# Scores moved ahead of a token product, and a layer norm's output made on GpSimd from mean and power

## The chip, the core and the metric

One core of a Trainium2 chip runs the whole program in one launch. The metric is the device time of that launch in microseconds (us). The engines are TensorE (PE, with its weight loads as PEld), VectorE (DVE), ScalarE (ACT), GpSimd (POOL) and SyncE (SP, whose queue issues most DMAs). Each works through its own queue in order; semaphores join them.

## What is computed

An input of 32 sequences x 750 frames x 8 channels becomes 92 patches of 16 frames for each sequence. Each patch (128 numbers) is multiplied with the token weight, which gives 92 tokens of 128 features. Then one gated attention block and one quantised feed-forward product follow, each behind a layer norm and with a residual:

```python
h = tok(x)                                  # 92 tokens x 128 for each of 32 sequences
xn = layernorm(h); xn = xn / rms(xn) * g
act = silu(xn @ uv_w.T + uv_b)              # u (256), v (256), base (128)
q, k = rope(base * gamma + beta)
kernel = square(relu((q @ k.T + bias) / sqrt(128)))
h = h + layernorm(h) + (u * (kernel @ v)) @ o_w.T + o_b
y = layernorm(h)
scale = 448 / max(abs(y))                   # one maximum over all tokens
h = h + fp8(y * scale) @ fp8(w) * (...)
```

The maximum over all tokens parts the program in two: no product of the feed-forward part can start before the last group's second layer norm.

## The kernel before

The 32 sequences are cut into 8 groups of 4 (368 tokens, handled as three tiles of 128 rows, of which the last overlaps). The loop over steps k, from -3 to 8, is written out by hand for each engine as a function `step(k)`, so the order of each queue is the order of its lines. In one step an engine works on several groups at different stages. TensorE's step k holds, in this order:

1. the base product of group k+1 (rope's input; `base_product`, L314 to L316),
2. the token product of group k+3 (L425, with the bias in L430),
3. the scores of group k (`scores`, L346),
4. the value product of group k+1 (L443 and again L314 to L316),
5. the transposes of group k+2's normed tokens (L460),
6. the product of kernel and values of group k (L475),
7. the two u products of group k+1, and the output product of group k (L499, L504),
8. the transposes of group k-1's second norm (`transpose_output`, L368).

In step 0 the token product comes ahead of the base product. The token product has no group left from step 5 on.

The scores of group k share the PSUM bank `so_ps` with the output product of group k-1. VectorE's `join` (L861) reads that bank, adds it to `h2` and counts `h2_ready`; `scores` waits for that (groups 5 to 7 use another bank and wait for `res_ready`). Both also wait for the rotated q and k (`rope_ready`).

VectorE's step k holds: join of k-1; gains of the first norm of k+2; statistics of the second norm of k-1; the bias addition to the scores of k (`scores_with_bias`, L927); means and variances of the second norm (`mv2`, `powin2`, L881); statistics of the token product of k+3 (L948); the cosine part of q's rotation of k+1 (L844); means of the first norm; `second_offset` of k-1 (L886: nmr = -mean x power); `first_variances` of k+3 (L962 to L966, three instructions with a wait between them); the gate (L836); the cosine part of k's rotation (L844); the other gate; `low_bits` (L972); the sine parts, `rotate_rest` (L852); the maximum over the second norm, `largest` (L901).

GpSimd's step k holds: cosine products of k+1 (`pcos`, L707); `second_powers` of k-1 (power -0.5, L725); sine products of k+1 (`psin`, L716, which need `bswp`, a copy by DMA with halves swapped); `second_output` of k-1 (`yn` = h2 x power + nmr, three tiles, L732), which waits for VectorE's nmr; `first_powers` of k+3 (L745). `rotate_rest` on VectorE waits for psin.

The last group's second norm is made at the end: its offset on VectorE (L886), two tiles on VectorE (L892), the third on ScalarE (L668), then the maximum (L1047).

Of the kernel before, what the change touches and what calls it, by code (L numbers as in the profile page):

```python
# [55 lines left out]
def build(nc, patches, tok_w, uv_t, o_t, ffn_w, cols, rows, bias_t, consts, out):  # L56
    ctx = ExitStack()
    with ctx:
# [49 lines left out]

        bn1, bn2 = sb("bn1", [128, NT, 6]), sb("bn2", [128, NT, 6])
        mv1 = [sb(f"mv1{p}", [128, NT, 2]) for p in (0, 1)]  # L110
        mv2 = sb("mv2", [128, NT, 2])
        guard = sb("guard", [128, NT])
        powin1 = [sb(f"powin1{p}", [128, 2 * NT]) for p in (0, 1)]
        powin2 = sb("powin2", [128, NT])
        rr1 = [sb(f"rr1{p}", [128, 2 * NT]) for p in (0, 1)]
# [27 lines left out]
        def sems(*names):  # L143
# [21 lines left out]
        cos_ready, p_ready, pow0_ready, pow1_ready, pow2_ready, yn_ready = sems(  # L165
            "cos_ready", "p_ready", "pow0_ready", "pow1_ready", "pow2_ready", "yn_ready")

        raw1, mean1, guard1, powin1_ready, gain_ready, scale_ready, resid_ready, low_ready = sems(
            "raw1", "mean1", "guard1", "powin1_ready", "gain_ready", "scale_ready", "resid_ready", "low_ready")
        half_ready, rope_ready, relu_ready, sum_ready, kern_ready, prod_ready = sems(  # L170
            "half_ready", "rope_ready", "relu_ready", "sum_ready", "kern_ready", "prod_ready")
        h2_ready, raw2, mean2, powin2_ready, offset2_ready, amax_ready = sems(
# [131 lines left out]
        def _(pe):  # L304
# [99 lines left out]
            def step(k):  # L404
# [3 lines left out]
                if g.last():  # L408


                    pe.wait_ge(wswp_ready, 1)
                    pe.wait_ge(res_ready, g.n)
                    split_product(scores_bank(g)[:, 0:T], (wswp[:, 0, :], wswp[:, 1, :]),
                                  (xnTh[g.par][:, :], xnTl[g.par][:, :]), True, True).then_inc(swp_ready, 1)
                g = k + 3
                if g.there():

# [13 lines left out]
                       start=False, stop=True).then_inc(h_ready, 1)  # L431
                if k.n == 0:
                    base_product(k + 1)
                if not k.last():
                    scores(k)
                g = k + 1
                if g.there():
# [115 lines left out]
        def _(act):  # L553
# [49 lines left out]
            def step(k):  # L603
                g = k + 1
                if g.there():
                    if g.c == 0:
                        act.wait_ge(col_in, 16)
                    wait(act, p_ready, g.n - 1)
                    silu(g, 0, base[g.par][:, :], ring[g.c % 2][:, 0:T], bias=col[:, C_BBASE:C_BBASE + 1])
                if g.last():  # L610
                    act.wait_ge(swp_ready, 1)
                    run(bswp[g.par][:, :], scores_bank(g)[:, 0:T], ACT.Silu,
                        bias=col[:, C_BBASES:C_BBASES + 1]).then_inc(swp_silu, 1)
                    transposed_output(k + -2)
                g = k + 2
                if g.there():

                    wait(act, scale_ready, g.n + 1)
                    wait(act, xt_ready, g.n - 1)
                    for j in range(NT):  # L620
                        last = run(xn[g.par][:, j, :], h_ps[g.par][:, j * D:(j + 1) * D], ACT.Identity,  # L621
                                   scale=rxg[:, j:j + 1], bias=nmrx[:, j:j + 1])
                    last.then_inc(xn_ready, 1)
                if not k.last():
                    scores_squared(k)
                g = k + 1
                if g.there():
                    wait(act, kv_ready, 2 * (g.n - 1))
                    for half in range(2):
                        silu(g, 1 + half, vv[g.par][:, 2 * half:2 * half + 2, :],  # L630
                             ring[(g.c + 1 + half) % 2][0:S, :].rearrange("p (b e) -> p b e", b=2))
                if isinstance(k.n, int) and k.n == LOOP_TO:
                    swap_weights()
                g = k + 2
                if g.there():

                    wait(act, xt_ready, g.n + 1)
                    run(xnTh[g.par][:, :], tr_ps[:, 0:T], ACT.Copy).then_inc(xnT_ready, 1)
                if k.n == -1:
                    kept_residual(k + 2)  # L640
                g = k + 1
                if g.last():
                    scores_squared(g)
                if g.there():
                    wait(act, prod_ready, 2 * (g.n - 1))
                    for c in range(2):
                        silu(g, 3 + c, uT[g.par][:, c, :], ring[(g.c + 3 + c) % 2][:, 0:T],
                             bias=col[:, C_BU0 + c:C_BU0 + c + 1])
                if k.n < G - 1:
                    magnitudes(k + -2)  # L650
                if k.n != -1:
                    kept_residual(k + 2)
                g = k + -1
                if k.last():

                    wait(act, offset2_ready, g.n + 1)
                    for j in range(1, NT):
                        last = run(yn[g.par][:, j, :], h2[:, (g.n * NT + j) * D:(g.n * NT + j + 1) * D], ACT.Identity,
                                   scale=rr2[g.par][:, j:j + 1], bias=nmr2[g.par][:, j:j + 1])
                    last.then_inc(yn_ready, 1)  # L660
                if not (k + 2).last() and not k.last():
                    transposed_output(k + -1)

            def step_past_last():

                wait(act, offset2_ready, G)
                p = (G - 1) % 2
                run(yn[p][:, NT - 1, :], h2[:, (G * NT - 1) * D:G * NT * D], ACT.Identity,  # L668
                    scale=rr2[p][:, NT - 1:NT], bias=nmr2[p][:, NT - 1:NT]).then_inc(yn_rest_ready, 1)
# [23 lines left out]
        def _(pool):  # L693
# [33 lines left out]
            def second_output(g):  # L727

                if g.there():
                    wait_apart(pool, offset2_ready, g.n + 1, con_in, 16)  # L730
                    for j in range(NT):
                        last = nc.gpsimd.tensor_scalar(yn[g.par][:, j, :], h2[:, (g.n * NT + j) * D:(g.n * NT + j + 1) * D],  # L732
                                                       rr2[g.par][:, j:j + 1], nmr2[g.par][:, j:j + 1], ALU.mult, ALU.add)
                    last.then_inc(yn_ready, 1)

            def first_powers(g):
# [10 lines left out]
            def step(k):  # L747
                cosines(k + 1)
                if (k + 1).last():
                    sines(k + 1)  # L750
                    second_powers(k + -1)
                else:
                    second_powers(k + -1)
                    sines(k + 1)
                if k.there() and not k.last():
                    second_output(k + -1)
                if k.last():
                    g = k + -1
                    pool.wait_ge(offset2_ready, g.n + 1)
                    nc.gpsimd.tensor_scalar(yn[g.par][:, 0, :], h2[:, g.n * NT * D:(g.n * NT + 1) * D],  # L760
                                            rr2[g.par][:, 0:1], nmr2[g.par][:, 0:1], ALU.mult, ALU.add).then_inc(yn_part_ready, 1)
                first_powers(k + 3)

            steps(pool, step)
# [3 lines left out]
        def _(dve):  # L768
# [101 lines left out]

            def second_means(g):
                if g.there():
                    wait_apart(dve, raw2, g.n + 1, con_in, 16)
                    for j in range(NT):
                        last = v.bn_aggr(mv2[:, j, :], bn2[:, j, :])
                    last.then_inc(mean2, 1)

            def second_variances(g):
                if g.there():
                    wait(dve, mean2, g.n + 1)  # L880
                    v.tensor_scalar(powin2[:, :], mv2[:, :, 1], EPS, None, ALU.add).then_inc(powin2_ready, 1)  # L881

            def second_offset(g):
                if g.there():
                    wait(dve, pow2_ready, g.n + 1)
                    v.scalar_tensor_tensor(nmr2[g.par][:, :], mv2[:, :, 0], -1.0, rr2[g.par][:, :],  # L886
                                           ALU.mult, ALU.mult).then_inc(offset2_ready, 1)
                    if not (g + 1).there():

                        wait(dve, offset2_ready, g.n + 1)  # L890
                        for j in range(NT - 1):
                            last = v.tensor_scalar(yn[g.par][:, j, :], h2[:, (g.n * NT + j) * D:(g.n * NT + j + 1) * D],  # L892
                                                   rr2[g.par][:, j:j + 1], nmr2[g.par][:, j:j + 1], ALU.mult, ALU.add)
                        last.then_inc(yn_ready, 1)

            def largest(g):
# [61 lines left out]
            def first_variances(g):  # L958

                if g.there():  # L960
                    wait(dve, mean1, g.n + 1)
                    v.tensor_scalar(guard[:, :], mv1[g.par][:, :, 1], EPS * EPS, EPS * EPS * EPS,  # L962
                                    ALU.mult, ALU.add).then_inc(guard1, 1)
                    v.tensor_scalar(powin1[g.par][:, 0:NT], mv1[g.par][:, :, 1], EPS, None, ALU.add)
                    wait(dve, guard1, g.n + 1)
                    v.tensor_tensor(powin1[g.par][:, NT:], mv1[g.par][:, :, 1], guard[:, :], ALU.max).then_inc(powin1_ready, 1)  # L966

            def low_bits(g):

# [5 lines left out]
            def step(k):  # L975
# [17 lines left out]
                first_statistics(k + 3)  # L993
                rotate(k + 1, 0)
                first_means(k + 3)
                second_offset(k + -1)
                first_variances(k + 3)
                if k.n == -2:

# [15 lines left out]
            def last_steps():  # L1015
# [1 line left out]
                k = Group(0, G - 1)  # L1017
                gate(k + -1, 1)
                scores_with_bias(k)
                second_offset(k + -2)  # L1020
                scale_weight()
                quantise_weight()
                largest(k + -2)
# [118 lines left out]
```

## Time and profile before

| | us |
|---|---|
| three runs | 103.0, 103.47, 104.37 |
| median | 103.47 |
| the profiled execution, whole | 102.75 |
| its span, first to last instruction | 101.0 |
| TensorE busy in it | 91.2 (90%) |
| VectorE busy | 82.4 (82%) |
| ScalarE busy | 63.6 (63%) |
| GpSimd busy | 45.2 (45%) |

The profile is of one execution; its rows give start and duration in us from the start of the span, and in brackets the idle time of the engine ahead of the instruction with what released it. Durations of one engine can overlap at the ends, as its instructions are pipelined, and the ends of matmuls are modelled. The granted TensorE clock is 0.995 of full speed in the mean.

### The profile page before, as it was taken

What the parts mean: (1) busy time and instruction counts of PE and PEld (TensorE: products, weight loads), DVE (VectorE), ACT (ScalarE), POOL (GpSimd) and SP (SyncE); (2) the same over time, 40 slices, a digit from 0 to 9 for tenths busy, and PEclk for the clock granted to TensorE, in tenths of its full rate; (3) what the DMA queues carried; (4) which work ended last, traced back from release to release, by engine and by line L of the source; (5) the groups of instructions that cost most, each with busy time, mean ns of one, the idle gap of its engine ahead of it and who ended that gap; (6) DMA issues with size and microseconds to landing.
All of it is one profiled execution on the core that took longest, in us unless ns stands there. A gap on an engine that the chain in (4) does not pass through costs nothing. (4 is left out here: it accounts for less than half of the span.)

```text
span 101.0 us, 2064 instructions
## 1 busy us (share of the span) xinstructions
PE 91.2 (90%) x676; PEld 81.4 (81%) x676; DVE 82.4 (82%) x299; ACT 63.6 (63%) x148; POOL 45.2 (45%) x59
## 2 busy tenths in 40 slices
PE   5963997999999999999999999999999999947870
PEld 2541696999999999999999999999899986546650
DVE  4599468669789969987996999579999988799950
ACT  3504689694883978597397859968836325535530
POOL 1085437436169438916953891890717043000000
PEclk9999999999999999999999999999999999999998
DMA  2950023050050014005101100300000000003485
GB/s 61 317 161 0 0 57 92 10 148 1 0 123 27 0 47 112 0 0 120 36 3 37 38 0 0 75 6 0 3 0 0 6 0 3 0 0 104 129 230 134
DMA packets 6492, 5.25 MB, mean 52 GB/s; under 512 B 849, under 2 KB 6353, under 8 KB 6482
## 3 DMA queue, kind: packets, MB, share of 16 engines
q1 hardware_dynamic: 6064, 4.93, 18.4%
q10 hardware_dynamic: 418, 0.20, 0.7%
q8 instruction: 5, 0.08, 0.3%
q14 instruction: 5, 0.04, 0.1%
HBM read 2.30 MB, written 1.51 MB: 38 GB/s over the span
## 5 line engine op out<-in xcount | busy, mean ns | idle before, releaser
L707 POOL TENSOR_TENSOR pcos<-base,con 128x368 f32<-128x368 f32 x8 | 7.8, 973 | 17.5 <-ACT base L565 17.5
L475 PE MATMUL bank<-kern,vv 92*128 92x92 f32 x128 | 15.6, 275 | 0.0
L475 PEld LDWEIGHTS bank<-kern,vv 92*128 92x128 f32 x128 | 14.9, 192 | 0.4 <-issue 0.2
L565 ACT ACTIVATE uT<-bank,col 128x368 f32<-128x368 f32 x16 | 8.2, 563 | 8.4 <-PE bank L316 8.4
L725 POOL TENSOR_TENSOR rr<-powin,expo 128x3 f32<-128x3 f32 x8 | 7.2, 902 | 10.0 <-DVE powin L881 9.9
L621 ACT ACTIVATE xn<-bank,nmrx,rxg 128x128 f32<-128x128 f32 x24 | 9.2, 458 | 3.6 <-DVE nmrx L942 3.6
L504 PE MATMUL bank<-wo,prod 128*128 128x128 f32 x84 | 10.5, 275 | 0.0
L504 PEld LDWEIGHTS bank<-wo,prod 128*128 128x128 f32 x84 | 10.3, 191 | 0.0
L836 DVE SCALAR_TENSOR_TENSOR prod<-bank,uT 128x368 f32<-128x368 f32 x16 | 8.4, 532 | 1.8 <-PE bank L475 1.8
L732 POOL TENSOR_SCALAR yn<-h,rr,nmr 128x128 f32<-128x128 f32 x18 | 9.3, 531 | 1.1 <-DVE nmr L886 0.6
L745 POOL TENSOR_TENSOR rr<-powin,expo 128x6 f32<-128x6 f32 x7 | 9.2, 1319 | 1.2 <-DVE powin L966 1.2
L716 POOL TENSOR_TENSOR psin<-bswp,con 128x368 f32<-128x368 f32 x8 | 8.0, 994 | 3.8 <-DMA bswp<-base 3.8
L587 ACT ACTIVATE h<-bank,nmra,ra 128x128 f32<-128x128 f32 x24 | 9.2, 462 | 0.0
L314 PE MATMUL bank<-xnTh,wuvh 128*128 128x368 f32 x24 | 9.2, 383 | 0.0
L316 PE MATMUL bank<-wuvl,xnTh 128*92 128x256 f32 x32 | 9.0, 280 | 0.0
L425 PEld LDWEIGHTS bank<-wtok,xT 128*128 128x128 f32 x48 | 6.5, 202 | 3.0 <-DMA xT<-patches 1.0
L314 PE MATMUL bank<-wuvh,xnTh 128*92 128x256 f32 x32 | 9.0, 280 | 0.0
L315 PE MATMUL bank<-wuvh,xnTl 128*92 128x256 f32 x32 | 9.0, 280 | 0.0
L565 ACT ACTIVATE vv<-bank 92x512 f32<-92x512 f32 x16 | 8.6, 580 | 0.4 <-PE bank L316 0.3
L534 PE MATMUL bank<-wout,yq 128*128 128x128 f32 x48 | 6.7, 285 | 2.4 <-DVE yq L1072 2.3
L534 PEld LDWEIGHTS bank<-wout,yq 128*128 128x128 f32 x48 | 5.7, 191 | 3.8 <-DVE yq L1072 1.9
L425 PE MATMUL bank<-wtok,xT 128*128 128x128 f32 x48 | 7.4, 293 | 1.4 <-DMA xT<-patches 0.8
(122 smaller groups left out, 235.9 us busy)
## 6 DMA issues: line engine op xcount, KB each, us to landing
xT<-patches SPq DMA_DIRECT2D x8, 184.0 KB, 2.6
bswp<-base SPq DMA_DIRECT2D x14, 92.0 KB, 2.1
out<-h SPq DMA_DIRECT2D x7, 128.0 KB, 1.9
wuv<-uv_t SPq DMA_DIRECT2D x1, 320.0 KB, 3.1
out<-h SPq DMA_DIRECT2D x1, 224.0 KB, 2.6
out<-h SPq DMA_DIRECT2D x2, 112.0 KB, 2.3
con<-consts SPq DMA_DIRECT2D x1, 156.0 KB, 3.6
wo<-o_t SPq DMA_DIRECT2D x1, 128.0 KB, 3.3
```

Source lines behind the costliest of these rows:

```text
L314: mm(to, w[0], x[0], start=first, stop=False)
L315: mm(to, w[1], x[0], start=False, stop=False)
L316: return mm(to, w[0], x[1], start=False, stop=last)
L425: mm(ps[:, j * D:(j + 1) * D], xT[g.par][:, t0:t0 + 128], wtok[:, :], start=(j == 0), stop=False)
L475: last = mm(per_batch(kv_ps[c], b), vv[g.par][:, b, c * 128:(c + 1) * 128], per_batch(kern[g.par], b), start=True, stop=True)
L504: last = mm(so_ps[:, j * D:(j + 1) * D], prod[g.par][:, c, t0:t0 + 128], wo[:, c, :], start=False, stop=(j == NT - 1 and c == 1))
L534: return mm(bank_[:, lo:lo + D], yq[q][:, t0:t0 + 128], wout[:, :], start=False, stop=stop)
L565: run(to, src, ACT.Silu, **kw).then_inc(silu_done, 1)
L587: last = run(h2[:, bass.ds(g.n * (NT * D) + j * D, D)], h_ps[g.par][:, j * D:(j + 1) * D], ACT.Identity, scale=ra1[g.par][:, j:j + 1], bia ...
L621: last = run(xn[g.par][:, j, :], h_ps[g.par][:, j * D:(j + 1) * D], ACT.Identity, scale=rxg[:, j:j + 1], bias=nmrx[:, j:j + 1])
L732: last = nc.gpsimd.tensor_scalar(yn[g.par][:, j, :], h2[:, (g.n * NT + j) * D:(g.n * NT + j + 1) * D], rr2[g.par][:, j:j + 1], nmr2[g.par] ...
L745: nc.gpsimd.tensor_tensor(rr1[g.par][:, :], powin1[g.par][:, :], expo[:, :], ALU.pow).then_inc(pow1_ready, 1)
```

## The change

Six things, in the order of the diff:

- The second norm's mean and variance, `mv2`, gets two buffers; the buffer `guard` goes.
- TensorE: in steps 1 to 6 the scores of k stand ahead of the token product of k+3. Step 0 stays as it was.
- GpSimd makes yn as (h2 - mean) x power, in place of h2 x power + nmr. It waits for the mean and for its own power, and for the earlier readers of the buffer, and no longer for VectorE's nmr. It stands behind `second_powers` and ahead of the sine products.
- VectorE makes nmr only for the last two groups, where ScalarE uses it. Its own two tiles of the last group take mean and power too, without the wait for nmr.
- VectorE's second means wait for yn of two groups before, and the second variances for the power of the group before.
- The guard of the first norm's variance is one maximum with a constant, in place of a product, a sum and a maximum with their wait.

```diff
-        mv2 = sb("mv2", [128, NT, 2])
-        guard = sb("guard", [128, NT])
+        mv2 = [sb(f"mv2{p}", [128, NT, 2]) for p in (0, 1)]
...
@@ TensorE, step(k): behind the base product of k+1
+                if k.n != 0 and not k.last():
+                    scores(k)
                 g = k + 3
                 if g.there():
...
                 if k.n == 0:
                     base_product(k + 1)
-                if not k.last():
+                if k.n == 0:
                     scores(k)
...
@@ ScalarE: yn of group 6, and of group 7's last tile
-                    wait(act, offset2_ready, g.n + 1)
+                    act.wait_ge(offset2_ready, 1)
...
-                wait(act, offset2_ready, G)
+                act.wait_ge(offset2_ready, 2)
...
@@ GpSimd, second_output(g)
-                    wait_apart(pool, offset2_ready, g.n + 1, con_in, 16)
+                    wait(pool, mean2, g.n + 1)
+                    wait(pool, pow2_ready, g.n + 1)
+                    wait(pool, amax_ready, g.n - 1)
+                    wait(pool, yt_ready, g.n - 1)
                     for j in range(NT):
                         last = nc.gpsimd.tensor_scalar(yn[g.par][:, j, :], h2[...],
-                                                       rr2[g.par][:, j:j + 1], nmr2[g.par][:, j:j + 1], ALU.mult, ALU.add)
+                                                       mv2[g.par][:, j, 0:1], rr2[g.par][:, j:j + 1], ALU.subtract, ALU.mult)
...
@@ GpSimd, step(k)
                 if (k + 1).last():
                     sines(k + 1)
-                    second_powers(k + -1)
-                else:
-                    second_powers(k + -1)
-                    sines(k + 1)
+                second_powers(k + -1)
                 if k.there() and not k.last():
                     second_output(k + -1)
+                if not (k + 1).last():
+                    sines(k + 1)
                 if k.last():
                     g = k + -1
-                    pool.wait_ge(offset2_ready, g.n + 1)
+                    pool.wait_ge(mean2, g.n + 1)
+                    pool.wait_ge(pow2_ready, g.n + 1)
...
@@ VectorE
             def second_means(g):
                 if g.there():
-                    wait_apart(dve, raw2, g.n + 1, con_in, 16)
+                    wait(dve, yn_ready, g.n - 1)
+                    wait(dve, raw2, g.n + 1)
...
             def second_variances(g):
                 if g.there():
                     wait(dve, mean2, g.n + 1)
-                    v.tensor_scalar(powin2[:, :], mv2[:, :, 1], EPS, None, ALU.add).then_inc(powin2_ready, 1)
+                    wait(dve, pow2_ready, g.n)
+                    v.tensor_scalar(powin2[:, :], mv2[g.par][:, :, 1], EPS, None, ALU.add).then_inc(powin2_ready, 1)
...
             def second_offset(g):
...
                     if not (g + 1).there():
 
-                        wait(dve, offset2_ready, g.n + 1)
                         for j in range(NT - 1):
...
-                                                   rr2[g.par][:, j:j + 1], nmr2[g.par][:, j:j + 1], ALU.mult, ALU.add)
+                                                   mv2[g.par][:, j, 0:1], rr2[g.par][:, j:j + 1], ALU.subtract, ALU.mult)
...
             def first_variances(g):
                     wait(dve, mean1, g.n + 1)
-                    v.tensor_scalar(guard[:, :], mv1[g.par][:, :, 1], EPS * EPS, EPS * EPS * EPS,
-                                    ALU.mult, ALU.add).then_inc(guard1, 1)
-                    v.tensor_scalar(powin1[g.par][:, 0:NT], mv1[g.par][:, :, 1], EPS, None, ALU.add)
-                    wait(dve, guard1, g.n + 1)
-                    v.tensor_tensor(powin1[g.par][:, NT:], mv1[g.par][:, :, 1], guard[:, :], ALU.max).then_inc(powin1_ready, 1)
+                    v.tensor_scalar(powin1[g.par][:, NT:], mv1[g.par][:, :, 1], EPS * EPS * EPS, None, ALU.max)
+                    v.tensor_scalar(powin1[g.par][:, 0:NT], mv1[g.par][:, :, 1], EPS, None, ALU.add).then_inc(powin1_ready, 1)
...
@@ VectorE, step(k) and last_steps()
                 first_means(k + 3)
-                second_offset(k + -1)
                 first_variances(k + 3)
...
-                second_offset(k + -2)
```

## Rows read from the trace of the kernel before

**Rows 1.** Engines' busy time in two of four loop periods (busy us, instructions, granted clock).
```profile
26.41:35.28 8.87, 8.87 (x74) 8.71 (x74) 8.31 (x33) 6.35 (x15) 5.68 (x7) 1.00 0.18 43
...
53.02:61.88 8.86, 8.86 (x74) 8.61 (x74) 7.99 (x33) 6.78 (x17) 5.68 (x7) 1.00 0.09 21
```

**Rows 2.** TensorE in order of time, steps 1 and 2: start, duration, line.
```profile
24.57 1.50 PE L504 MATMUL bank<-wo,prod 128*128 128x128 f32 x12
...
26.41 0.83 PE L425 MATMUL bank<-wtok,xT 128*128 128x128 f32 x6
...
33.11 1.50 PE L504 MATMUL bank<-wo,prod 128*128 128x128 f32 x12
34.44 0.49 PE L368 MATMUL bank<-con,yn 128*128 128x128 f32 x3
...
35.28 0.83 PE L425 MATMUL bank<-wtok,xT 128*128 128x128 f32 x6
...
36.13 0.81 PE L346 MATMUL bank<-qT,kT 128*92 128x92 f32 x8
```

**Rows 3.** VectorE in order of time, steps 0 to 2; in brackets the idle time before.
```profile
26.17 0.56 DVE L861 TENSOR_TENSOR h<-bank,h 128x384 f32<-128x384 f32 x1 [0.47 <-PE bank L504]
...
34.76 0.54 DVE L861 TENSOR_TENSOR h<-bank,h 128x384 f32<-128x384 f32 x1
...
37.05 0.54 DVE L927 TENSOR_TENSOR ssum<-bank,biasT 92x368 f32<-92x368 f32 x1 [0.82 <-PE bank L346]
...
39.24 0.70 DVE L886 SCALAR_TENSOR_TENSOR nmr<-mv,rr 128x3 f32<-128x3 f32 x1
...
40.16 0.53 DVE L836 SCALAR_TENSOR_TENSOR prod<-bank,uT 128x368 f32<-128x368 f32 x1
40.61 0.71 DVE L844 SCALAR_TENSOR_TENSOR kT<-pcos,col,tk 128x368 f32<-128x368 f32 x1
...
43.62 0.54 DVE L861 TENSOR_TENSOR h<-bank,h 128x384 f32<-128x384 f32 x1
```

**Rows 4.** GpSimd in order of time: step 2, and one output in step 6.
```profile
36.19 0.97 POOL L707 TENSOR_TENSOR pcos<-base,con 128x368 f32<-128x368 f32 x1 [2.12 <-ACT base L565]
38.09 0.85 POOL L725 TENSOR_TENSOR rr<-powin,expo 128x3 f32<-128x3 f32 x1 [0.93 <-DVE powin L881]
38.91 1.01 POOL L716 TENSOR_TENSOR psin<-bswp,con 128x368 f32<-128x368 f32 x1
40.05 1.59 POOL L732 TENSOR_SCALAR yn<-h,rr,nmr 128x128 f32<-128x128 f32 x3
...
76.78 1.40 POOL L732 TENSOR_SCALAR yn<-h,rr,nmr 128x128 f32<-128x128 f32 x3 [0.60 <-DVE nmr L886]
```

**Rows 5.** VectorE in order of time at the start: three of the first group's instructions.
```profile
6.23 0.49 DVE L962 TENSOR_SCALAR guard<-mv 128x3 f32<-128x3 f32 x1
...
6.75 0.16 DVE L966 TENSOR_TENSOR powin<-mv,guard 128x3 f32<-128x3 f32 x1
6.83 0.26 DVE L798 TENSOR_SCALAR tq<-con,col 128x92 f32<-128x92 f32 x1
```

**Rows 6.** VectorE in order of time in steps 5 and 6.
```profile
67.14 0.58 DVE L844 SCALAR_TENSOR_TENSOR kT<-pcos,col,tk 128x368 f32<-128x368 f32 x1
...
71.48 0.54 DVE L927 TENSOR_TENSOR ssum<-bank,biasT 92x368 f32<-92x368 f32 x1 [0.20 <-PE bank L346]
71.98 1.30 DVE L844 SCALAR_TENSOR_TENSOR qT<-pcos,col,tq 128x368 f32<-128x368 f32 x1
```

**Rows 7.** VectorE in order of time at the last group's second layer norm.
```profile
84.58 0.16 DVE L886 SCALAR_TENSOR_TENSOR nmr<-mv,rr 128x3 f32<-128x3 f32 x1
84.78 0.60 DVE L892 TENSOR_SCALAR yn<-h,rr,nmr 128x128 f32<-128x128 f32 x2
85.47 0.55 DVE L1047 TENSOR_REDUCE xmag<-yn 128x1 f32<-128x385 f32 x1
```

**Rows 8.** ScalarE at the same place.
```profile
84.78 0.49 ACT L668 ACTIVATE yn<-h,nmr,rr 128x128 f32<-128x128 f32 x1 [1.01 <-DVE nmr L886]
```

More of the change, by code:

```diff
@@ L166, in build @@
             "cos_ready", "p_ready", "pow0_ready", "pow1_ready", "pow2_ready", "yn_ready")
-        raw1, mean1, guard1, powin1_ready, gain_ready, scale_ready, resid_ready, low_ready = sems(
-            "raw1", "mean1", "guard1", "powin1_ready", "gain_ready", "scale_ready", "resid_ready", "low_ready")
+        raw1, mean1, powin1_ready, gain_ready, scale_ready, resid_ready, low_ready = sems(
+            "raw1", "mean1", "powin1_ready", "gain_ready", "scale_ready", "resid_ready", "low_ready")
         half_ready, rope_ready, relu_ready, sum_ready, kern_ready, prod_ready = sems(
@@ L750, in step @@
                     sines(k + 1)
-                    second_powers(k + -1)
-                else:
-                    second_powers(k + -1)
-                    sines(k + 1)
+                second_powers(k + -1)
                 if k.there() and not k.last():
                     second_output(k + -1)
+                if not (k + 1).last():
+                    sines(k + 1)
                 if k.last():
                     g = k + -1
-                    pool.wait_ge(offset2_ready, g.n + 1)
+                    pool.wait_ge(mean2, g.n + 1)
+                    pool.wait_ge(pow2_ready, g.n + 1)
+                    pool.wait_ge(amax_ready, g.n - 1)
+                    pool.wait_ge(yt_ready, g.n - 1)
                     nc.gpsimd.tensor_scalar(yn[g.par][:, 0, :], h2[:, g.n * NT * D:(g.n * NT + 1) * D],
-                                            rr2[g.par][:, 0:1], nmr2[g.par][:, 0:1], ALU.mult, ALU.add).then_inc(yn_part_ready, 1)
+                                            mv2[g.par][:, 0, 0:1], rr2[g.par][:, 0:1], ALU.subtract, ALU.mult).then_inc(yn_part_ready, 1)
                 first_powers(k + 3)
@@ L872, in second_means @@
                 if g.there():
-                    wait_apart(dve, raw2, g.n + 1, con_in, 16)
+                    wait(dve, yn_ready, g.n - 1)
+                    wait(dve, raw2, g.n + 1)
                     for j in range(NT):
-                        last = v.bn_aggr(mv2[:, j, :], bn2[:, j, :])
+                        last = v.bn_aggr(mv2[g.par][:, j, :], bn2[:, j, :])
                     last.then_inc(mean2, 1)
@@ L885, in second_offset @@
                     wait(dve, pow2_ready, g.n + 1)
-                    v.scalar_tensor_tensor(nmr2[g.par][:, :], mv2[:, :, 0], -1.0, rr2[g.par][:, :],
+                    v.scalar_tensor_tensor(nmr2[g.par][:, :], mv2[g.par][:, :, 0], -1.0, rr2[g.par][:, :],
                                            ALU.mult, ALU.mult).then_inc(offset2_ready, 1)
                     if not (g + 1).there():
-                        wait(dve, offset2_ready, g.n + 1)
                         for j in range(NT - 1):
                             last = v.tensor_scalar(yn[g.par][:, j, :], h2[:, (g.n * NT + j) * D:(g.n * NT + j + 1) * D],
-                                                   rr2[g.par][:, j:j + 1], nmr2[g.par][:, j:j + 1], ALU.mult, ALU.add)
+                                                   mv2[g.par][:, j, 0:1], rr2[g.par][:, j:j + 1], ALU.subtract, ALU.mult)
                         last.then_inc(yn_ready, 1)
```

## The prediction

> **What bounds the kernel now.** I read three views in this order. First the busy time by engine, cut at the starts of the token products, so that each stretch is one loop period [rows 1]. The reader is to see that TensorE's busy time is the whole of each of the four stretches (8.87 of 8.87 us in the first, 8.86 of 8.86 us in the last) at the full granted clock, while VectorE has 8.0 to 8.3 us, ScalarE under 7 and GpSimd under 6. Then TensorE alone in order of time [rows 2]: no row from step 1 to step 5 carries a note of idle time; the next product always stands behind the last. So in steps 1 to 4 the period is TensorE's own work, and an instruction taken from another engine there gains nothing. Third, the other engines in order of time, to see by how much each is early [rows 3, 4]: VectorE stands idle 0.82 us each period ahead of the bias addition, until the scores come [rows 3]. That idle time costs nothing, since TensorE has work meanwhile.
>
> Hence the question for every edit: does it put a wait on TensorE (which costs), or does it shorten the start or the end, where TensorE waits for others (which gains)?
>
> **Part 1: the scores ahead of the token product, in steps 1 to 4.** In steps 5 and 6 there is no token product left, and step 0 keeps its order, so four steps change. TensorE's work is the same. What changes is when the scores' own wait is looked at. Scores of group k wait for the join of group k-1 (h2_ready), because both use one PSUM bank. Behind this wait now stand the token product, the value product and all the rest of TensorE's queue.
>
> Step 1: the output product of group 0 starts at 24.57 and lasts 1.50, so ends at 26.07 [rows 2]; the join starts at 26.17 behind 0.47 us of idle time, so it is bound by that product, with 0.10 for the handing over, and ends at 26.73 [rows 3]. With 0.10 again for the way back (an estimate: the same gap in the other direction) the scores can start at 26.83. TensorE comes to them at 26.41, where now the token product starts [rows 2]. A wait of **0.42 us**; bounds 0.37 to 0.47, from 0.05 either side in the handing over.
>
> Steps 2 to 4: here the three transposes lie between output product and base product, so TensorE is later. In step 2 the output product ends at 33.11 + 1.50 = 34.61, the join could start at 34.71 (it starts at 34.76, behind the rest of VectorE's queue), lasts 0.54, and the scores could start at 34.71 + 0.54 + 0.10 = 35.35; TensorE is there at 35.28 [rows 2, 3]. So 0.07 us if VectorE is free in time. Whether it is, depends on part 2.
>
> **Part 2: GpSimd's order, and VectorE's without the offset.** VectorE loses nmr in each of steps 1 to 5: 0.70 us as measured, though it has 3 elements a partition; the last group's, with the same form, takes 0.16 [rows 3, 7]. The long one starts at 39.24 and ends at 39.94, and GpSimd's sine product runs from 38.91 to 39.92 [rows 4]: two-input instructions wait for each other's end. The first rotation at 71.98 shows it too, 1.30 against 0.58 for the same shape [rows 6]. So the 0.70 is 0.16 of work and a wait for psin.
>
> The change takes nmr away but moves psin behind the three instructions of yn. I reckon from the start of the scores, which moves with the change. The second power starts 38.09 - 36.13 = 1.96 us after it and ends at 2.81 (the cosines end at 37.16, earlier, so they don't hold it) [rows 2, 4]. yn follows without a wait for VectorE and takes 1.40 alone or 1.59 beside a rotation: it ends at 4.2 to 4.4. psin takes 1.01 and ends at 5.2 to 5.4, or 5.3 to 5.5 with 0.10 for the waits that GpSimd now has between power and yn [rows 4]. The gate starts at 40.16, when the kernel-value product hands over, and kT's rotation 0.45 later [rows 3]; counted from the scores' new place (35.28, since the token product is now behind them) that is 4.88 and 5.33. So psin's end falls just on kT's start: kT is held by b = 0 to 0.17 us; I take **0.15**, the upper part, as GpSimd must also share with the query rotation before it.
>
> From kT's start to the next join are 43.62 - 40.61 = 3.01 us [rows 3]; with kT at 0.58 as when alone [rows 6] instead of 0.71, 2.88. The join then starts 5.33 + b + 2.88 = 8.21 + b after the scores, and lets go of the next scores at 8.21 + b + 0.54 + 0.10 = 8.85 + b. TensorE is there after one period of 8.86 [rows 1]. The wait in steps 2 to 4 is thus the larger of 0.07 and b: 0.15 each, **0.45 us** for the three. Bounds: 0.0 each (the join and TensorE meet) to 0.55 each (b = 0.5, GpSimd 0.35 later than reckoned). Where psin goes late, rotate_rest is next behind it; it starts 1.5 us after kT and so has cover. The powers of the first norm behind psin are wanted only in the next step.
>
> The idle 0.82 us of VectorE and nmr's 0.70 move to a place ahead of the gate, which waits for TensorE anyway; nothing is gained there.
>
> The Trainium skill (SBUF — State Buffer, section "Who interferes with whom") has a rule for these rows: a VectorE instruction with two SBUF inputs and a GpSimd instruction that reads SBUF take one shared port, and whichever starts second waits until the other has ended altogether. The trace agrees, with 0.70 and 1.30 us. By that rule kT could be held for nearly all of psin's 1.01 us, if psin started just ahead of it; that is the first rival below.
>
> **Part 3: steps 5 and 6.** The scores keep their place, but psin of the last but one group also comes after yn, near the rotation at 67.14 [rows 6]. A hold of b there moves the rest of VectorE's queue; ahead of the next bias addition lies 0.20 us of idle time [rows 6], so TensorE sees b - 0.20. I bound b by 0 and 0.6 and take 0.10 for the effect: bounds 0 and 0.4. Part of it is covered, since the next rotation waits for a psin anyway (the 1.30).
>
> **Part 4: the guard.** Three linked instructions become two independent ones, in every group. In the loop VectorE has time over: nothing. At the start the first group's chain counts. guard starts at 6.23 and the linked maximum at 6.75, and the next instruction, which is not linked, follows 0.08 later [rows 5]. The maximum's place and its link go: **-0.12** (bounds -0.20 and 0).
>
> **Part 5: the end.** The offsets of the last two groups stay, since ScalarE uses them. VectorE's two tiles of the last group no longer wait for the offset: nmr at 84.58, tiles at 84.78, a step of 0.20 where an unlinked one takes 0.08 [rows 5, 7]. ScalarE's third tile ends at 84.78 + 0.49 = 85.27 [rows 8], and the maximum starts at 85.47, so with its handing over of 0.10 it could start at 85.37; VectorE's own way gives 85.35. **-0.10 to -0.12**; I take -0.12 (bounds -0.20 and 0.05, the latter for the added wait on the second power ahead of the variance). GpSimd's earlier tile of group 6 gains nothing: the maximum of that group waits for ScalarE's tiles, which still wait for the offset.
>
> **Sum.** 0.42 + 0.45 + 0.10 - 0.12 - 0.12 = +0.73 us. The profiled execution took 102.75 us with a span of 101.0, so 103.5 for a like one. The median of the three runs is 0.72 above it (103.47, from 103.0 to 104.37), so **104.2 us** in their measure. About 2% (2.07 us) is what a measurement of this kernel can tell from no change, so this is within it.
>
> **Rivals.**
> 1. *psin falls fully on kT* (slower). If yn is held up by VectorE's two-input rotation and starts late, psin starts just ahead of kT and holds it for up to 1.0 us; the join goes late by as much, and the scores' wait, now in front of everything, takes it over in each of steps 2 to 4. For: the wait for a whole psin is in the trace twice, and my reckoning puts its end within 0.2 us of kT. Against: once kT is first, psin waits instead, with cover behind. Price 3 x 1.0 + 0.42 + 0.40 - 0.24 = +3.6: 107 us. It passes 2% from b about 0.55 on (0.42 + 1.65 + 0.25 - 0.24 = 2.08), which is GpSimd 0.4 us later than reckoned.
> 2. *The scores never wait* (not slower). The lighter VectorE brings the join early enough, and the first one's 0.42 is given back at the start. Only the ends are left: -0.24, 103.2 us. For: step 2 lacks just 0.07. Against: step 1's join is bound by TensorE's own product, with VectorE idle 0.47 ahead of it.
> 3. *The earlier scores shorten the period*, because the idle 0.82 ahead of the bias addition was the bound: 4 x 0.82 = 3.3 less, 100.2 us. For: it is VectorE's largest wait. Against: TensorE has no idle time for it to be taken from.
>
> **How the numbers follow.** Forecast 0.70, rival 1 0.12 (with b over 0.55), rival 2 0.14, rival 3 0.04. The bounds of the sum are 0.37 + 0 + 0 - 0.20 - 0.20 = 0.0 and 0.47 + 1.65 + 0.40 + 0.05 = +2.6; both ends at once in all terms are unlikely, so the upper side is cut to +2.2, 105.7. The lower side takes in rival 2 and goes to 103.0. Rival 1's most and rival 3 are left out. Faster by over 2%: 0.04 (rival 3). Slower by over 2%: rival 1 and a little of the forecast's upper end, 0.13. Within: 0.83.
>
> **What would show it.** TensorE idle at the scores (L346's successor) in step 1, about 0.4 us, released by VectorE's join; 0.0 to 0.3 in each of steps 2 to 4; periods of 8.9 to 9.2 us. VectorE's wait ahead of the bias addition small, and one ahead of the gate in its place. psin behind yn, ending near kT's start, and kT long if they meet. At the end 0.1 less from nmr to the maximum. Wrong it would be if the periods fall under 8.8 us (then TensorE wasn't the bound), or if kT takes over 1.1 us in the loop.

## The result and the profile after

The changed kernel takes **106.36 us** (median of six runs, 106.31 to 106.41) where the kernel before, on the same chip, takes 102.98: 1.0322 times as long, 95% interval 1.0299 to 1.0345. Forecast were 104.2 (103.0 to 105.7): the sign was right, the size was not, and the time lies above the range. The forecast stood on a median of 103.47 for before; from base to base, the change is +3.38 us where +0.73 was forecast. The profiled execution took 106.38 us with a span of 104.6, so 3.6 us more than the profiled one of before.

First the busy time by loop period, in the columns of [rows 1]; a period now runs from scores to scores.

```profile
26.83:36.50 9.67, 9.10 (x73) 8.63 (x73) 8.17 (x31) 7.10 (x16) 6.72 (x7) 1.00 0.17 39
...
55.81:64.80 8.99, 8.99 (x74) 8.74 (x75) 7.45 (x28) 6.52 (x16) 6.72 (x7) 1.00 0.09 21
```

The period is 9.67 us where it was 8.86, with TensorE busy for 9.10 of it: it now waits, at the full granted clock. GpSimd has 6.72 us where it had 5.68. TensorE in order of time says where it waits (answers to [rows 2]). The row of its weight loads shows the gap from the last load, 0.88 us; the period grew by 0.80:

```profile
26.83 0.89 PE L345 MATMUL bank<-qT,kT 128*92 128x92 f32 x8 [0.21 <-DVE h L867]
...
36.50 0.89 PE L345 MATMUL bank<-qT,kT 128*92 128x92 f32 x8 [0.57 <-DVE h L867]
...
68.01 1.99 PE L476 MATMUL bank<-kern,vv 92*128 92x92 f32 x16 [0.23 <-ACT kern L580]
```

```profile
36.50 0.73 PEld L345 LDWEIGHTS bank<-qT,kT 128*92 128x92 f32 x8 [0.88 <-DVE h L867]
```

In steps 1 to 4 each wait is at the scores, for VectorE's join. Measured by where TensorE came to the same place before, the scores start 0.42 us late in step 1 (26.83 against 26.41), 1.22 in step 2 (36.50 against 35.28), 2.04 in step 3, 2.79 in step 4. The scores of step 5 are 2.87 late, the kernel-value product of that step, which waits for ScalarE's kernel values, 3.18, and the maximum at the end 3.59 (89.06 against 85.47): 0.3 more in step 5 and 0.4 at the end.

Why the join is late is in VectorE's and GpSimd's rows (answers to [rows 3, 4]):

```profile
35.91 0.54 DVE L867 TENSOR_TENSOR h<-bank,h 128x384 f32<-128x384 f32 x1
...
41.45 0.54 DVE L842 SCALAR_TENSOR_TENSOR prod<-bank,uT 128x368 f32<-128x368 f32 x1 [1.35 <-PE bank L476]
41.91 1.35 DVE L850 SCALAR_TENSOR_TENSOR kT<-pcos,col,tk 128x368 f32<-128x368 f32 x1
...
45.57 0.54 DVE L867 TENSOR_TENSOR h<-bank,h 128x384 f32<-128x384 f32 x1
```

```profile
38.54 0.85 POOL L726 TENSOR_TENSOR rr<-powin,expo 128x3 f32<-128x3 f32 x1 [0.90 <-DVE powin L889]
39.57 2.36 POOL L736 TENSOR_SCALAR yn<-h,mv,rr 128x128 f32<-128x128 f32 x3 [0.18 <-POOL rr L726]
41.89 0.97 POOL L717 TENSOR_TENSOR psin<-bswp,con 128x368 f32<-128x368 f32 x1
```

The three tiles of yn take 2.36 us, not 1.40 to 1.59. So psin starts at 41.89, 0.02 ahead of kT's rotation at 41.91, and the rotation takes 1.35 where it takes 0.58 alone: it is held for most of psin's length (0.77 of 0.97). VectorE idles 1.35 ahead of the gate, so it had time enough, only not behind it.

### The profile page after: what moved, and what is told of

Same layout as the page of the kernel before. It is cut to its first block and busy times, and to the rows that moved or that the text cites. A ratio compares the mean times of both kernels' runs of the same rounds, so it can differ in the third digit from the quotient of the medians.

```text
span 104.6 us, 2075 instructions
## 1 busy us (share of the span) xinstructions
PE 92.8 (89%) x676; PEld 81.5 (78%) x676; DVE 82.2 (79%) x285; ACT 65.0 (62%) x148; POOL 51.4 (49%) x59
## 5 line engine op out<-in xcount | busy, mean ns | idle before, releaser
L736 POOL TENSOR_SCALAR yn<-h,mv,rr 128x128 f32<-128x128 f32 x18 | 14.1, 798 | 1.0 <-POOL rr L726 1.0
L749 POOL TENSOR_TENSOR rr<-powin,expo 128x6 f32<-128x6 f32 x7 | 10.6, 1507 | 1.0 <-DVE powin L970 1.0
L566 ACT ACTIVATE vv<-bank 92x512 f32<-92x512 f32 x16 | 9.1, 588 | 2.3 <-PE bank L315 2.2
L345 PE MATMUL bank<-qT,kT 128*92 128x92 f32 x64 | 6.8, 250 | 1.8 <-DVE h L867 1.8
```

Source lines behind the costliest of these rows:

```text
L566: run(to, src, ACT.Silu, **kw).then_inc(silu_done, 1)
L749: nc.gpsimd.tensor_tensor(rr1[g.par][:, :], powin1[g.par][:, :], expo[:, :], ALU.pow).then_inc(pow1_ready, 1)
```

## Experiments

Ratios are to the kernel before, measured beside each run (102.98 to 103.03 us). In the diffs, a minus line is that of the changed kernel unless the text says otherwise.

**1. yn by multiply and add.** The values of yn differ (h2 x power + mean).

```diff
-  mv2[g.par][:, j, 0:1], rr2[g.par][:, j:j + 1], ALU.subtract, ALU.mult)
+  rr2[g.par][:, j:j + 1], mv2[g.par][:, j, 0:1], ALU.mult, ALU.add)
```

> GpSimd's yn is made by multiply and add from the same two operands (power and mean) in the same place, so the values of yn differ from the reference's and nothing else does. Theory A (the form costs: subtract-multiply takes 0.80 us a tile where multiply-add took 0.45, which puts psin on the key rotation, makes the join late and so the scores): tiles back at 0.45 to 0.55, psin 0.8 to 0.9 earlier, key rotation at 0.6 to 0.75, TensorE's wait at the scores 0.4 in step 1 and 0.07 to 0.2 in steps 2 to 4, in all 103.3 to 104.0 us. Theory B (GpSimd's order alone costs, yn ahead of psin whatever its form): key rotation stays near 1.3, 105.5 to 106.4 us. Theory C (the second operand, a strided mean, is what makes the tile slow): tiles stay at 0.80 and the time at 106.4.

Measured: 103.91 us, 1.0086 (1.0070 to 1.0103), 2.45 less than the changed kernel by one pair of operations on GpSimd. GpSimd, VectorE and the weight loads:

```profile
38.93 1.31 POOL L736 TENSOR_SCALAR yn<-h,rr,mv 128x128 f32<-128x128 f32 x3 [0.18 <-POOL rr L726]
40.21 0.96 POOL L717 TENSOR_TENSOR psin<-bswp,con 128x368 f32<-128x368 f32 x1
```

```profile
41.27 0.59 DVE L850 SCALAR_TENSOR_TENSOR kT<-pcos,col,tk 128x368 f32<-128x368 f32 x1
```

```profile
35.86 0.73 PEld L345 LDWEIGHTS bank<-qT,kT 128*92 128x92 f32 x8 [0.19 <-DVE h L867]
```

Theory A. psin ends at 41.17, 0.10 ahead of kT, as the forecast's sum had it to within 0.2, and the rotation takes 0.59, although yn still stands ahead of psin; so theory B falls. The strided mean is an operand here too, so theory C falls.

**2. The scores back behind the token product.** The first two lines of the diff's TensorE part go; `scores(k)` stands in its old place.

> The changed kernel with the scores back behind the token product in all steps. Theory A (a late join costs only where the scores stand in front of other work): yn stays at 2.36 and the key rotation at 1.3, but the token product covers the late join; periods 8.85 to 8.95, in all 103.2 to 103.9 us. Theory D (the held rotation itself costs, through the gate and the value products behind it): periods stay over 9.3, 105 us or more.

Measured: 103.69 us, 1.0076 (1.0050 to 1.0103). The time is as theory A said, but one of its steps is not: the rotation isn't held.

```profile
40.63 0.59 DVE L848 SCALAR_TENSOR_TENSOR kT<-pcos,col,tk 128x368 f32<-128x368 f32 x1
...
42.86 0.60 DVE L856 SCALAR_TENSOR_TENSOR qT<-psin,col,qT 128x368 f32<-128x368 f32 x1 [0.74 <-POOL psin L715]
...
44.36 0.55 DVE L865 TENSOR_TENSOR h<-bank,h 128x384 f32<-128x384 f32 x1
```

```profile
39.18 2.72 POOL L734 TENSOR_SCALAR yn<-h,mv,rr 128x128 f32<-128x128 f32 x3 [0.18 <-POOL rr L724]
41.86 0.97 POOL L715 TENSOR_TENSOR psin<-bswp,con 128x368 f32<-128x368 f32 x1
```

```profile
65.29 1.99 PE L474 MATMUL bank<-kern,vv 92*128 92x92 f32 x16 [0.29 <-ACT kern L578]
```

With the scores later, the power is later too, and kT comes while yn runs: it slips in between two tiles, and yn takes 2.72. Now psin is so late that the sine parts wait 0.74 for it, and the join starts at 44.36, 0.74 later than before [rows 3]. Yet the periods are 8.85 to 8.9 us, since the scores come at 45.06, when this join is just over: **a join that comes this late costs nothing behind the token product.** Theory D isn't tested here, since no rotation is held; experiment 7 holds it. What is left, 0.7 us, lies in step 5 (0.29 idle for the kernel values, where no token product covers) and at the end.

**3. Only the scores moved**, in the kernel before.

```diff
+                if k.n != 0 and not k.last():
+                    scores(k)
                 g = k + 3
...
-                if not k.last():
+                if k.n == 0:
                     scores(k)
```

> The kernel before with the scores ahead of the token product, and nothing else. Theory A: a wait of 0.4 in step 1 and 0.05 to 0.15 in each of steps 2 to 4, so 0.5 to 0.9 over before, 103.3 to 104.0 us. Theory E (the scores' place is the loss by itself, GpSimd has no part): 105.5 to 106.4 us.

Measured: 104.07 us, 1.0100 (1.0085 to 1.0115): theory A, a little above its span. The weight loads of the scores in steps 1 and 2:

```profile
27.23 0.73 PEld L346 LDWEIGHTS bank<-qT,kT 128*92 128x92 f32 x8 [0.52 <-DVE h L863]
...
36.24 0.73 PEld L346 LDWEIGHTS bank<-qT,kT 128*92 128x92 f32 x8 [0.19 <-DVE h L863]
```

A wait also costs some 0.08 behind it: step 5's scores, which don't wait, start 63.29 - 54.34 = 8.95 after those of step 4, where the same stretch of work took 61.88 - 53.02 = 8.86. The first product's weights are loaded only when the wait is over (load at 36.24, product at 36.25), where before the load stood ahead (35.95 and 36.13). Theory E falls, by 1.4 us.

**4. The sine products ahead of yn**, yn still by subtract and multiply.

```diff
                 second_powers(k + -1)
+                if not (k + 1).last():
+                    sines(k + 1)
                 if k.there() and not k.last():
                     second_output(k + -1)
-                if not (k + 1).last():
-                    sines(k + 1)
```

> The changed kernel with the sine products ahead of yn again, in all steps, yn still subtract-multiply at 0.80 a tile. Theory A: psin ends well ahead of the key rotation, which now meets one yn tile instead and waits 0.1 to 0.8 for it; scores' wait 0.1 to 0.4 in steps 2 to 4, in all 103.5 to 104.8 us. Theory B (order alone is the cause): the whole loss of steps 2 to 4 goes, 103.5 us. If the slow yn costs wherever it stands: 106 us.

Measured: 104.37 us, 1.0143 (1.0105 to 1.0182).

```profile
40.21 0.96 POOL L717 TENSOR_TENSOR psin<-bswp,con 128x368 f32<-128x368 f32 x1 [1.42 <-DMA bswp<-base]
41.16 2.35 POOL L736 TENSOR_SCALAR yn<-h,mv,rr 128x128 f32<-128x128 f32 x3
```

```profile
45.05 0.73 PEld L345 LDWEIGHTS bank<-qT,kT 128*92 128x92 f32 x8 [0.34 <-DVE h L867]
```

Within theory A's span, and against B: order alone doesn't bring it to 103.5. Nor does the slow yn cost wherever it stands, which would be 106. By the rotation (0.59 to 0.68) and the waits of steps 2 to 4 (0.19 to 0.34) the loop is nearly as in experiment 3, so taking psin out of kT's way by order undoes most of the loop's loss too; the slow yn costs the rest in the last steps. In this step psin starts no earlier than behind the fast yn of experiment 1, as it waits for its copy by DMA, 1.42 us.

**5 and 6. Which operation is slow.** One run each, with add in place of subtract, and with multiply and subtract; the durations of the instructions decide, not the single times.

```diff
+  mv2[g.par][:, j, 0:1], rr2[g.par][:, j:j + 1], ALU.add, ALU.mult)
...
+  rr2[g.par][:, j:j + 1], mv2[g.par][:, j, 0:1], ALU.mult, ALU.subtract)
```

> The changed kernel with GpSimd's yn as (h2 + mean) x power, so the sign of the mean in it is other than the reference's. Theory A1 (what is slow is subtract as the first operation): tiles at 0.45 us, time near e1's, 103.5 to 104.2. Theory A2 (every pair but multiply-add is slow): tiles stay at 0.80, 106.2 to 106.6.

> The changed kernel with GpSimd's yn as h2 x power - mean, so the mean is not multiplied by the power as the reference has it. Theory A1 (subtract first is slow): tiles at 0.45 us and 103.5 to 104.2. Theory A2 (every pair but multiply-add is slow): 0.80 and 106.2 to 106.6. Theory A3 (any pair with a subtract is slow): 0.80 here and 0.45 in the run with add and multiply.

Measured: 103.81 and 106.42 us. The instructions that write yn on GpSimd (ns least/median/most), in the first and in the second:

```profile
L736 POOL TENSOR_SCALAR yn<-h,mv,rr x18: 450/452/453, 30.0 to 78.2; 128x128 f32<-128x128 f32 x18
```

```profile
L736 POOL TENSOR_SCALAR yn<-h,rr,mv x18: 794/796/802, 30.0 to 81.2; 128x128 f32<-128x128 f32 x18
```

Theory A3: the two pairs with a subtract take 0.80 us, whether it is first or second; the two without one 0.45.

**7. Both parts undone**: experiments 1 and 2 together, with yn's values as in 1.

> The changed kernel with the scores behind the token product and GpSimd's yn by multiply and add of the same operands; left of the change are yn ahead of psin without the wait for nmr, the guard and the end. The values of yn differ from the reference's. If the two parts undone make up the whole loss and the rest gives what was forecast for guard and end: 0.1 to 0.3 below before, 102.7 to 103.0 us. If psin behind yn costs by itself: 103.2 or more.

Measured: 103.25 us, 1.0017 (0.9989 to 1.0044). No difference from before that can be told; the time lies on the side of the second theory (103.2 or more). The rows agree with it: psin, now behind yn, starts at 40.45 and holds kT in steps 1 to 4 here too.

```profile
40.63 1.19 DVE L848 SCALAR_TENSOR_TENSOR kT<-pcos,col,tk 128x368 f32<-128x368 f32 x1
...
44.12 0.54 DVE L865 TENSOR_TENSOR h<-bank,h 128x384 f32<-128x384 f32 x1
...
67.34 0.91 DVE L848 SCALAR_TENSOR_TENSOR kT<-pcos,col,tk 128x368 f32<-128x368 f32 x1
```

kT takes 1.19 where it was 0.71, and the join starts 0.5 later than in [rows 3]. Yet the token products of steps 1 to 4 start 8.83 to 8.90 us apart, as before: **a held rotation costs nothing in these steps while the scores stand behind the token product**, against theory D of experiment 2. What the run loses comes later. In step 5 kT took 0.58 [rows 6]; here psin ends at 66.88 + 0.98 = 67.86 and holds it, and in step 6 TensorE's scores come at 70.86 against 70.56.

**8. Guard and end alone**, in the kernel before: the guard as one maximum, VectorE's last two tiles from mean and power.

> The kernel before with the guard as one maximum and with VectorE's last two tiles made from mean and power without the wait for the offset, and nothing else. By the forecast's terms: 0.12 less at the start and 0.07 to 0.12 less at the end, 102.75 to 102.9 us where before has 103.0. If the start is bound by the loads and not by the guard: only the end's part, 102.9 to 103.0.

Measured: 102.80 us, 0.9974 (0.9949 to 0.9998): 0.18 less than before, which as a time fits the first theory. The profile places only a part of it. The end, in answer to [rows 7]:

```profile
84.60 0.16 DVE L885 SCALAR_TENSOR_TENSOR nmr<-mv,rr 128x3 f32<-128x3 f32 x1
84.68 0.60 DVE L890 TENSOR_SCALAR yn<-h,mv,rr 128x128 f32<-128x128 f32 x2
85.42 0.55 DVE L1042 TENSOR_REDUCE xmag<-yn 128x1 f32<-128x385 f32 x1
```

From nmr to the maximum 0.82 instead of 0.89: 0.07 gained. At the start nothing shows: TensorE's token product of step 0 begins at 17.22 against 17.19.

**9. More work on GpSimd ahead of psin**, in the changed kernel.

```diff
                     second_output(k + -1)
+                    nc.gpsimd.memset(spare[:, 2 * k.n, :], 0.0)
+                    nc.gpsimd.memset(spare[:, 2 * k.n + 1, :], 0.0)
                 if not (k + 1).last():
                     sines(k + 1)
```

> The changed kernel with two fills of an unused tile (128x128 each) on GpSimd between yn and the sine products in steps 1 to 6, so that psin starts some 0.1 to 0.3 us later and GpSimd has more to do. Theory F (who comes first holds: psin starts 0.02 us ahead of the key rotation in the changed kernel, so a psin a little later lets the rotation go first and runs beside the second gate): key rotation back at 0.6 us, join 0.3 to 0.7 earlier, waits at the scores down by as much in steps 2 to 4, in all 104.5 to 105.6 us, faster although more is done. Theory G (what counts is only how late psin ends, as the sine parts wait for it): the time rises by the fills, 106.6 to 107.2 us.

Measured: **104.13 us**, 1.0114 (1.0088 to 1.0139): 2.2 us faster than the changed kernel, with more to do.

```profile
38.95 2.36 POOL L737 TENSOR_SCALAR yn<-h,mv,rr 128x128 f32<-128x128 f32 x3 [0.18 <-POOL rr L727]
...
41.39 0.21 POOL L760 MEMSET spare<- 128x128 f32 x1
41.56 1.17 POOL L718 TENSOR_TENSOR psin<-bswp,con 128x368 f32<-128x368 f32 x1
```

```profile
41.28 0.59 DVE L853 SCALAR_TENSOR_TENSOR kT<-pcos,col,tk 128x368 f32<-128x368 f32 x1
```

```profile
44.87 0.73 PEld L346 LDWEIGHTS bank<-qT,kT 128*92 128x92 f32 x8 [0.19 <-DVE h L870]
```

Theory F, and by more than it said. yn is as slow as ever, but kT starts first and psin waits for it; the second gate and `low_bits` cover psin, and the scores' waits are back at experiment 3's least. So, with the scores in front, the hold of kT is most of the loss of steps 2 to 4, and the slow yn made it by putting psin at just that moment.

## Why the prediction was wrong

**What bounds the kernel: right.** TensorE's own work is the period of before; every loss is a wait that was put on TensorE, and VectorE's freed time gained nothing (experiment 3 has the nmr still and differs from experiment 1 by 0.16 us).

**Part 1, the scores' own wait: right in kind, and to the hundredth by luck.** In step 1 the scores start at 26.83, as reckoned. But the output product came 0.04 later in this execution (24.61 against 24.57), and the way back from the join took 0.06 where 0.10 was taken. Left out was the 0.08 behind each wait. Steps 1 to 4 together cost 0.84 where nothing holds the rotation (experiment 1, up to the scores of step 5), and the move alone +1.04 in all (experiment 3).

**Part 2: this is the step that failed.** "yn follows without a wait for VectorE and takes 1.40 alone or 1.59 beside a rotation": I took the duration of multiply-add for the new pair. It takes 2.36, and psin, reckoned to end on kT's start, began there. b was 0.77 and not 0.15, and steps 2 to 4 lost 0.75 to 0.82 each. kT at 1.35 is also the prediction's own sign of being wrong (over 1.1 in the loop). With a fast pair in the same place (experiment 1) the measured change is +0.88 where +0.73 was forecast; part of that nearness is luck, as the 0.24 forecast for guard and end wasn't gained there. The bound of b at 0.5 was also drawn too close: the new form of instruction didn't stand in the trace, and its price wanted a bound of its own from both sides.

The **first rival** is what happened, though not for the reason that it gave (a yn held up by VectorE): yn started 0.18 behind its power. Its price, +3.6, equals the 3.6 between the profiled executions by luck: steps 2 to 4 cost 2.4 and not 3.0, and the end lost 0.4 where 0.24 was to be gained at the start and the end. The chance of 0.12 was far too small for a near meeting of two instructions reckoned to 0.2 us.

Who holds whom goes by the order of the starts. In steps 2 to 4 psin's record begins 0.02 to 0.03 us ahead of kT's, and kT takes 1.34 to 1.35; in experiment 9 psin begins 0.28 behind, kT takes 0.59 and psin 1.17 in place of 0.97. In step 1 kT's record begins 0.01 ahead (32.22 against 32.23) and kT takes 1.38 all the same, so the records don't tell starts as near as this. The Trainium skill's rule in SBUF — State Buffer, "Who interferes with whom", that whichever issues first has the shared port pair for its whole instruction, agrees with these rows, but not with those of GpSimd's powers. In the kernel before, a rotation with two SBUF inputs runs in 0.59, as alone, wholly inside a power that began ahead of it:

```profile
41.60 1.32 POOL L745 TENSOR_TENSOR rr<-powin,expo 128x6 f32<-128x6 f32 x1
```

```profile
42.13 0.59 DVE L852 SCALAR_TENSOR_TENSOR qT<-psin,col,qT 128x368 f32<-128x368 f32 x1
```

**Part 3: the path that it names gave nothing here.** kT of step 5 takes 0.65, and the scores of step 6 are no later than the kernel-value product of step 5 (3.17 against 3.18). What step 5 lost, 0.3, came by a path that the forecast left out: the join, late by the hold of step 4, stands ahead of the bias addition, and ScalarE's kernel values follow that.

```profile
64.86 0.54 DVE L867 TENSOR_TENSOR h<-bank,h 128x384 f32<-128x384 f32 x1
...
66.25 0.52 DVE L934 TENSOR_TENSOR ssum<-bank,biasT 92x368 f32<-92x368 f32 x1
```

**Part 4: not seen.** In experiment 8 the stretch from the first statistics to the powers' inputs took 1.32 us in place of 1.76, but the statistics started 0.47 later in that execution, and TensorE's first transposes came at 9.91 against 9.89. Whether the guard's 0.12 is there is left open; the 0.18 of that run's median leaves room for it. **Part 5: 0.07** of the forecast 0.12. In the changed kernel the end lost 0.4 instead:

```profile
81.93 0.55 DVE L908 TENSOR_REDUCE amax<-yn 128x1 f32<-128x384 f32 x1 [0.24 <-POOL yn L736]
...
86.16 0.27 DVE L894 SCALAR_TENSOR_TENSOR nmr<-mv,rr 128x3 f32<-128x3 f32 x1
...
88.24 0.16 DVE L894 SCALAR_TENSOR_TENSOR nmr<-mv,rr 128x3 f32<-128x3 f32 x1
88.32 0.60 DVE L899 TENSOR_SCALAR yn<-h,mv,rr 128x128 f32<-128x128 f32 x2
89.06 0.56 DVE L1049 TENSOR_REDUCE xmag<-yn 128x1 f32<-128x385 f32 x1
```

The maximum of group 5 waits 0.24 for the slow yn, ahead of the last gates, which makes 0.27 of it; and nmr of group 6 takes 0.27, not 0.14, beside GpSimd's tile, of which I had only said that it gains nothing.

**Rivals 2 and 3** fell: the scores did wait, and no period got shorter.

## What to carry to other kernels

A wait that moves ahead of other work on the bounding engine turns the slack of whoever releases it into time: price it with the latest that the releaser can be. Steps 2 to 4 lost 2.4 us with the scores in front and the rotation held, 0.4 with the scores in front and no hold (experiment 1), and nothing with the hold and the scores behind (experiment 7). An operation's form on GpSimd must be priced by a row of that same form; where none stands in the trace, bound it up to double, and see what the longer one would meet. Where two instructions of VectorE and GpSimd with SBUF inputs are reckoned to meet within a few tenths, take both orders as cases of like chance.

## What the runs showed of the hardware

On GpSimd a 128x128 tensor-scalar instruction (fp32, a mean and a power for each partition) takes 0.45 us with multiply-add or add-multiply and 0.80 with subtract-multiply or multiply-subtract; on VectorE subtract-multiply and multiply-add take the same 0.34 us. A small delay of GpSimd, two fills of 0.21 us, took 2.2 us off the whole, since it changed who held the other. GpSimd's sine products hold a rotation of VectorE that starts behind them; a power, 1.32 us long, didn't in the rows shown.
